# An interaction-tower kernel: near rows sent before SP's wait for the next tile, and the addition of sums put first on VectorE

### What does this kernel compute?

```python
e = jnp.stack([tbl_0[ids[:, 0]], ..., tbl_38[ids[:, 38]]], axis=1)     # 1024 x 39 x 16
X0 = Xi = e
for W in (W0, W1):                                   # (39*39) x 128, (39*128) x 128
    z = jnp.einsum('bmd,bnd->bdmn', X0, Xi)
    z = z.reshape(z.shape[0], z.shape[1], M0 * mi)
    Xi = jnp.einsum('bdp,po->bod', z, W)
    res.append(Xi)
z = jnp.sum(jnp.concatenate(res, axis=1), axis=-1)   # 1024 x 256
h = jnp.concatenate([z, dense_ctx], axis=1)
h = jnp.maximum(h @ W_top1 + b_top1, 0.0)
h = jnp.maximum(h @ W_top2 + b_top2, 0.0)
y = h @ W_top3
```

### What was edited?

SP's list for a chunk begins with the copy of the former chunk's near products, ahead of the wait for the next tile's rows (`s_ready`) and of the loads of `a_sb`. VectorE's list for a chunk begins with `keep_x1g`, ahead of the near products and the squares. No instruction is added or removed.

```diff
@@ SP @@
             def chunk(t, q):
 
                 c = CHUNKS * t + q
+                if c > 1:
+                    load_extra(c - 1)
                 if q == 0:
                     sp.wait_ge(s_ready, 4 * (t + 1))
                 wait(sp, z_ready, STEPS * (c - 1))
                 for j in range(len(TURNS)):
                     if c or j == 2:
                         load_turned(sp, t, q, 0, j)
-                if c > 1:
-                    load_extra(c - 1)
                 for shift in SHIFTS[1:]:
                     if c or shift != FIRST_BY_ACT:
                         load_shifted(sp, t, q, shift)
@@ VectorE @@
             def chunk(t, q):
 
                 c = CHUNKS * t + q
+                if c >= 2:
+                    keep_x1g(c - 2)
                 near_products(t, q)
                 squares(t, q)
-                if c >= 2:
-                    keep_x1g(c - 2)
                 for s in range(STEPS):
                     product(t, q, s)
```

### What does the profiler show before the change?

How to read it: one execution, slowest core, us unless ns; L and a number is a source line. 1 busy time by engine, 2 the same in 40 slices (tenths; PEclk the granted TensorE clock), 3 DMA queues, 4 the chain that set the end, 5 groups by cost and what they waited for, 6 DMA issues and landing times.

```text
span 476.4 us, 10424 instructions
## 1 busy us (share of the span) xinstructions
PE 404.4 (85%) x4156; PEld 386.3 (81%) x4156; DVE 278.6 (58%) x548; ACT 140.5 (29%) x350; POOL 230.2 (48%) x238
## 2 busy tenths in 40 slices
PE   0842996889869997899969996999799996989987
PEld 0732986779869997899959996999799996989986
DVE  1758994489826772578545882677257845473120
ACT  3140024322213324333403521332433341242321
POOL 6777777777777773777177726775000000000000
PEclk9957698789879999899989998999989998999999
DMA  5946891897045631664055604562164305630000
GB/s 163 253 100 172 226 230 48 211 243 168 8 112 146 170 85 34 187 160 126 3 145 165 193 8 108 151 171 81 40 181 127 107 6 149 184 114 13 3 0 2
DMA packets 45418, 57.07 MB, mean 120 GB/s; under 512 B 9758, under 2 KB 23129, under 8 KB 45114
## 3 DMA queue, kind: packets, MB, share of 16 engines
q1 hardware_dynamic: 37076, 53.19, 39.0%
q0 software_dynamic: 7488, 1.93, 3.8%
q10 hardware_dynamic: 806, 1.28, 1.0%
HBM read 13.70 MB, written 0.00 MB: 29 GB/s over the span
## 4 chain that ended last, share of the span: by engine, by line
PE 69%; issue 9%; DMA 6%; DVE 5%; SPq 5%; POOL 4%; ACT 1%; ACTq 0%; DVEq 0%
PE acc L753 32%; PE top_ps L813 13%; PE wide L796 5%; POOL rows_sb L391 4%; DMA b_sb<-s_sb 4%; PE wide L730 3%; SPq L286 3%; PE top_ps L837 3%; PE wide L772 2%; PE xg_ps L813 2%; PE wide L879 2%; PE top_ps L827 2%; DVE z_sb L513 2%; PE xg_ps L783 2%; DMA a_sb<-s_sb 1%
## 5 line engine op out<-in xcount | busy, mean ns | idle before, releaser
L391 POOL DMA_INDIRECT rows_sb<-in_tbl,ids_sb x234 | 230.0, 983 | 100.2 <-issue 70.1
L753 PE MATMUL acc<-w_sb,z_sb 128*128 128x128 f32 x1536 | 214.7, 292 | 39.5 <-issue 30.7
L753 PEld LDWEIGHTS acc<-w_sb,z_sb 128*128 128x128 f32 x1536 | 198.8, 206 | 44.1 <-issue 42.3
L651 ACT COPY g_sb<-wide 128x320 f32<-128x320 f32 x124 | 89.7, 730 | 232.7 <-PE wide L796 232.7
L513 DVE TENSOR_TENSOR z_sb<-b_sb,a_sb 117x512 f32<-117x512 f32 x192 | 122.7, 688 | 5.4 <-DMA a_sb<-s_sb 3.6
L813 PE MATMUL top_ps<-g_sb,w_sb 128*128 128x128 f32 x546 | 73.6, 280 | 1.6 <-ACT y_sb L671 1.6
L813 PEld LDWEIGHTS top_ps<-g_sb,w_sb 128*128 128x128 f32 x546 | 66.8, 194 | 2.9 <-ACT y_sb L671 1.8
L481 DVE TENSOR_TENSOR near_sb<-s_sb,a_sb 78x512 f32<-78x512 f32 x32 | 22.1, 691 | 73.6 <-DMA z_sb<-near_sb 71.6
L642 ACT COPY left_sb<-wide 128x128 f32<-128x128 f32 x128 | 41.4, 326 | 18.5 <-PE wide L772 18.5
L796 PE MATMUL wide<-xd_sb,x1g_sb 32*128 32x80 f32 x1024 | 35.7, 278 | 4.2 <-DVE x1g_sb L499 4.2
L796 PEld LDWEIGHTS wide<-xd_sb,x1g_sb 32*128 32x128 f32 x1024 | 33.8, 198 | 5.2 <-DVE x1g_sb L499 4.9
(11 more groups left out here) (88 smaller groups left out, 260.6 us busy)
## 6 DMA issues: line engine op xcount, KB each, us to landing
b_sb<-s_sb SPq DMA_DIRECT2D x95, 234.0 KB
a_sb<-s_sb SPq DMA_DIRECT2D x179, 78.0 KB
z_sb<-near_sb SPq DMA_DIRECT2D x32, 132.0 KB
rows_sb<-in_tbl,ids_sb POOLq DMA_INDIRECT x234, 4.9
small_ids_sb<-in_small_ids SPq DMA_DIRECT2D x2, 1152.0 KB, 7.5
hot_ids_sb<-in_hot_ids SPq DMA_DIRECT2D x5, 384.0 KB
w_sb<-in_w SPq DMA_DIRECT2D x2, 640.0 KB
wt_sb<-in_wt SPq DMA_DIRECT2D x2, 512.0 KB, 5.0
```

Source lines behind the costliest of these rows:

```text
L391: nc.gpsimd.indirect_dma_start(rows_sb[:, u, f * DIM:(f + 1) * DIM], None, tables[f], bass.IndirectOffsetOnAxis(ap=ids_sb[:, t, f:f + 1], ...
L651: nc.scalar.copy(kept_samples(c - 1)[:, r], summed(r)).then_inc(g_ready, 1)
L753: last = nc.tensor.matmul(acc[c % 2][:, g * OUT:(g + 1) * OUT], z_sb[:, slot, g * 128:(g + 1) * 128], w0_sb[:, s, :], start=(s == 0 and g ...
```

### How fast was the old version?

| | |
|---|---|
| time, median of 3 runs | 477.39 us (473.45 to 478.39) |
| the profiled execution | 478.29 us, its span 476.4 us |
| busy share | TensorE 85%, VectorE 58%, GpSimd 48%, ScalarE 29% |
| mean granted TensorE clock | 0.931 |
| chain that ended last, by engine | TensorE 69%, issue 9%, DMA 6%, VectorE 5%, SP's queue 5%, GpSimd 4% |
| DMA engines, in the slices from 83 to 119 us | 8, 9 and 7 tenths busy |

### Did it help?

The edit saved 8.4% of the run time.

The changed kernel takes 435.49 us, median of 3 runs (434.18 to 438.96), against 477.39 us before: a ratio of 0.9156 with a 95% interval of 0.904 to 0.9272. The profiled execution is the longest of the three: 438.96 us, span 437.0 us, mean granted clock 0.945 against 0.957 in the two others.

A forecast was written before the change was run, and what follows sets the result against it. TensorE sets the pace except for stops at tile ends; 25.9 us of stops, about 11 of slow clock and 2 between the first tiles make 39: 477.4 - 39 = 438, plus 1 for new waits, 439 us, 433 to 451 in 8 of 10.

The forecast's parts named there:

- The stops and their cause: Each tile's end, before a chunk's first weighing: TensorE stops 4.70 us because SP sends ready near products behind its next-tile wait.
- TensorE would stop two slots later: Tile ends without VectorE's move: TensorE's sum of the last chunk stands behind near products awaiting the next tile's rows; unsized.
- The sum: Tile ends: five stops of 21.6 us and one of 4.25 make 25.9 us; slow clock after six adds about 11.
- The first two tiles: Between the first two tiles: a seventh stop counted at 2 us, as DMA engines are busy and loads become the bound.
- New waits: Anywhere in the changed kernel: an allowance of 1 us for small new waits, raising 438 to 439 us.
- The way to the slower side: All 30 chunks: loads held until near products are made, 1.4 us each, costing 42 us, about 481 us; slower 0.01.

### Why was the prediction right?

The main cause: before, the near rows of a tile's last chunk lay ready for 14 us behind SP's wait for the next tile, and TensorE stopped for 4.2 to 4.7 us at the end of each tile until they had landed. Behind each of the six stops from the second tile's end on, the granted clock was 0.50 to 0.58 for the next 3.7 us; one of these stretches (its bounds and length; busy us and instructions of PE, its weight loads, DVE, ACT and POOL; granted clock, DMA share, GB/s):

```profile
243.70:247.40 3.70, 3.61 (x20) 3.42 (x20) 3.48 (x8) 0.00 (x0) 2.78 (x4) 0.54 0.64 196
```

With both moves these stops are gone, and a tile takes 45.2 us in place of 51.4.

- **The stops and their cause.** The trace named no releaser for them; the prediction read it from three rows: the products made at 224.85, the copy sent at 239.86, TensorE going on at 243.79. The measurement bears it out: with the copy sent right behind the wait but ahead of three loads, the stop was 1.85 us and the kernel took 450.5 us; with the copy ahead of the wait too, there was none and it took 435.5.
- **The two moves need each other.** The prediction said that without VectorE's move TensorE would stop two slots later. With SP's move alone it did, for 2.4 to 3.3 us at the ends of six tiles, 15.4 us in all, and the runs took 457 to 471 us. With VectorE's move alone the time did not change (475.3 against 476.2 us, 95% interval of the ratio 0.9928 to 1.0009), though TensorE's waits for the sum, 4.2 us before, were gone.
- **The sum.** The prediction put six stops at 25.9 us and their slow clock at 11: 37 us. In the traces, the five tiles from the first of these stops to the last took 257.5 us before and 226.5 after, 31.0 us less, 6.2 for each stop with its clock, so 37 for six. This term was right.
- **The first two tiles** were put at 2 us, with the loads taking over. They gave about 4: TensorE came to the last chunk of the second tile at 131.76 us in place of 135.88. The rows fit that loads take over: TensorE's stop of 4.27 us at the end of the first tile became one of 5.41 us one chunk later, where the DMA engines were 79% busy. The near rows, made at 83.31, were sent at 87.19, behind loads in SP's list, and used 6.3 us later, in place of the 3.8 to 3.9 of the tile ends looked at. But TensorE's other waits from 60 to 131 us fell from 5.9 us to 2.1. The rest of the 4 us has no row of its own.

```profile
93.52 2.05 PE L753 MATMUL acc<-w_sb,z_sb 128*128 128x128 f32 x8 [5.41 <-issue]
```

- **New waits** were put at 1 us. In the middle tiles there are none: TensorE is busy in 45.20 of 45.20 us. This term and the one before it make 3 of the 3.5 us between 439 and 435.5. The two traces close as well: 37 us and 4, less 1.6 us that the changed kernel's profiled run lost to a slow clock at its end, is the 39.4 us between the spans of 476.4 and 437.0.
- **The way to the slower side**, that holding each chunk's loads until its near products are made would reach TensorE in every chunk, did not happen: TensorE has no idle time in a middle tile, and with the old order in all but a tile's first chunks the kernel was slower, 443.3 us.
- **What the prediction had not seen.** It gave the whole gain to the ends of tiles. With both moves made in a tile's first chunks alone the kernel took 443.3 us, 33 of the 41 us, since a new stop of 0.3 to 1.1 us then stands ahead of each tile's first chunk, whose near rows are sent behind three loads. Before, TensorE came to that chunk too late to wait for them. So in the middle tiles the new order in the other chunks removes no stop of the kernel before; it keeps this one from arising.

### What carries over to other kernels?

Where an engine stands still and the trace names no releaser, follow the data that it lacks: find when it was made, when it was sent, and what stood between in the sender's list. A list that is worked through in order should send what is ready before it waits for what is not, and a move of this kind has to be followed to the next consumer: here the stop would only have moved two steps on if a second list had not been put in order too. A stop of TensorE is then priced with the slow stretch behind it, read from rows at either clock.

### What was not expected of the hardware?

How far the clock falls is not set by the length of the stop alone. Before, stops of 4.2 to 4.7 us were followed by 16 matmuls in 3.2 to 3.8 us instead of 1.79. With the near rows sent right behind the wait, six stops of 1.8 us left the clock up. With SP's move alone, two stops in one execution were as good as equal and had opposite outcomes: behind 2.41 us, ending at 187.11, the granted clock was 1.00 over the next 4 us and 10 matmuls (L813) took 1.38 us; behind 2.40 us, ending at 285.49, it was 0.50 and they took 2.50:

```profile
188.18 1.38 PE L813 MATMUL top_ps<-g_sb,w_sb 128*128 128x128 f32 x10
...
287.43 2.50 PE L813 MATMUL top_ps<-g_sb,w_sb 128*128 128x128 f32 x10
```

What the outcome hangs on, these runs do not show. Near the end of the kernel TensorE stops for 1.56 us in both kernels, and 78 matmuls behind it took 8.95 us before and 10.57 us after; first before, then after, from the timelines:

```profile
460.05 8.95 PE L813 MATMUL xg_ps<-g_sb,w_sb 128*128 128x128 f32 x78 [1.56 <-ACT g_sb L711]
```

```profile
418.93 10.57 PE L813 MATMUL xg_ps<-g_sb,w_sb 128*128 128x128 f32 x78 [1.56 <-ACT g_sb L711]
```

The stretch of the changed kernel in which the time goes, in the same columns as the stretch shown for the kernel before, with a granted clock of 0.65 (before, it was 1.00 from 460.4 to 470 us):

```profile
419.30:424.00 4.70, 4.70 (x30) 4.70 (x30) 0.00 (x0) 0.00 (x0) 0.00 (x0) 0.65 0.00 0
```

So 1.6 us of the profiled run went to the clock there, behind a stop of the same length that had left the clock up before. The Trainium skill, "TensorE: Matmul & The Clock Gate", Part 1, says that the clock has two levels, half and full, and that the same kernel shows different numbers of slow matmuls from run to run. The rows agree on the two levels: 16 matmuls took 3.75 us at a granted clock of 0.50, and 1.79 at 1.00. On the second point, three runs of the changed kernel had a mean granted clock of 0.945, 0.957 and 0.957; the number of slow matmuls is known for the profiled one only.
